# Loads in order of need on one queue, three normalisations moved from ScalarE to VectorE, new hand-written orders, and an output product padded from 32 to 128 rows

## The chip, the cores and the metric

The kernel runs on one core of a Trainium2 chip. The metric is the device time of one execution in microseconds. A change of under 0.5% is about what a measurement of this kernel cannot tell from none.

## The reference, cut to what matters

The input x has 8 sequences of 1024 tokens with 128 channels, in float32. Four sublayers follow each other, and each has a layer norm ahead of it and one behind it:

```
x = x + layernorm(attn(layernorm(x)))        # phase A: 16 heads of 8 channels
x = x + layernorm(channel_mix(layernorm(x))) # phase B
x = x + layernorm(recurrence(layernorm(x)))  # phase C: 32 states
x = x + layernorm(moe(layernorm(x)))         # phases R and X: 8 experts of 176, top 2, and a shared one of 352

# phase A, linear attention over 512 tokens with 32 random features per head
q, k, v = split(x @ w_qkv.T);  q, k = rope(q), rope(k)
phi(t) = exp(sorf(t) - sum(t*t)/2) / sqrt(32)
out = (phi(q) @ (phi(k).T @ v)) / max(phi(q) @ sum(phi(k)), eps);  y = out @ w_out.T
# phase B: xr, xk mix a token with the one before it (sequences of 1024)
y = sigmoid(xr @ W_r) * (square(relu(xk @ W_k)) @ W_v)
# phase C
lam = sigmoid(u @ Wl.T + bl);  h_t = lam_t * h_(t-1) + (u @ Wb.T)_t;  y = h @ Wc.T + u * Dp
# phases R and X
scores = softmax(x @ gate_w.T); the best two, scaled to sum 2.5, weigh
silu(x @ w_gate_e) * (x @ w_up_e) @ w_down_e; the shared expert is added
```

## The kernel before

The tokens are cut into 16 blocks of 512 (four tiles of 128). The residual `xres` stays in SBUF for the whole run. A phase of a block begins with the statistics of the layer norm on VectorE (DVE, `bn_stats` L198, `bn_aggr` L158), a power of -1/2 on GpSimd (POOL, `root`, L166 to L171), the normalisation itself on ScalarE (ACT, `normalise_act`, four instructions of 128x128, L222) and four transposes on TensorE (PE, L230). It ends with the same statistics of its result, `apply` on ACT and the addition to `xres` on POOL (L250).

Phase A makes q, k and v (L313, L322), copies them from PSUM (`k_lin`, `q_lin`, L482), swaps neighbouring channels by a DMA of the queue of SyncE (SP, `a_swap_sp`, `swapped`), finishes the rotation on DVE (L421 to L427), and makes keys (L338, L341) and queries (L380, L383), states and outputs. Phase C scans 32 states along the tokens (`hs`, 32 partitions) and multiplies them by `wc_sb` (`c_out_pe`, L718). Phase R computes the scores of the experts (`r_scores_dve`, L818, L820; `r_top_dve` up to L856, which writes the combination weights `cexp`). Phase X takes 14 chunks of 128 hidden channels: for each `x_hidden_pe` issues three products for the gate (L905 to L907) and three for the up half (L910 to L912) with the weights split in two float32r parts (by `split_hi_act` on ACT, L976, and `split_lo_pool` on POOL); `silu` on ACT (L945), the product on DVE (L960, `gu`), the weighing on POOL (L972), and `x_down_pe` (L928).

Five engines run their own instruction lists, and no scheduler stands behind them: the order of the calls is written by hand for each engine in `fill()`, in `steady(i)`, which runs for i from 0 to 11, and in `drain()`. Phases of different blocks lie beside each other: while phase X works on one block, A, B, C and R work on the blocks after it. Semaphores keep the data in order, and a wait holds back all that stands behind it on its engine. Before the first phase X (`x_hidden_pe(pe, 0, 0)`) the fill has little but dependent work. PSUM banks are handed on by name: bank 0, for one, is used by the scores of R, and the next keys cannot write it until `r_scores_dve` has read it.

The loads are issued by two engines: SP issues block 0 of x, the constants, the weights of A, blocks 1 and 2 and the small weights of B, C and R; ACT issues, ahead of its first calculation, the gate weights `wg`, the down weights `wd` in two pieces and blocks 3 to 15 of x. The up weights `wu` follow on SP into the same staging tile as `wg`.

Of the kernel before, what the change touches and what calls it, by code (L numbers as in the profile page):

```python
# [52 lines left out]
def build(nc, x, wqkv, wout, consts, s1c, s23, scl, wr, wk, wv, mu, wlb, bl, wc, dp, gate, wg, wu, wd, out):  # L53
    ctx = ExitStack()
    with ctx:
# [21 lines left out]
        wc_sb = sb("wc_sb", [NS, D])  # L77
# [9 lines left out]
        warm = sb("warm", [P, NB])  # L87


        l_consts, l_rope = sem("l_consts"), sem("l_rope")  # L90
# [322 lines left out]
        def a_cat_dve(dve, b, n):  # L413
# [3 lines left out]
            if first(b) and n == 0:  # L417
                dve.wait_ge(l_rope, 16)
# [230 lines left out]
        lam, bu, hs = sb("lam", [NS, TB]), sb("bu", [NS, TB]), sb("hs", [NS, 2, TB])  # L649
# [47 lines left out]
        def c_scan_dve(dve, b):  # L697

            par = b % 2
            dve.wait_ge(c_th, b + 1)  # L700
            after(dve, c_h, b)
            for h in range(2):
                dve.tensor_scalar(lam[:, h * HB:(h + 1) * HB], th[h * NS:(h + 1) * NS, :], 0.5, 0.5,
                                  ALU.mult, ALU.add).then_inc(c_lam, 1)
            dve.wait_ge(c_lam, 2 * b + 2)
            dve.wait_ge(c_bu, b + 1)
            after(dve, C.y, b - 1)
            dve.tensor_tensor_scan(hs[:, par, :], lam[:, :], bu[:, :],
                                   hs[:, 0, TB - 1:TB] if par else 0.0, ALU.mult, ALU.add).then_inc(c_h, 1)
# [205 lines left out]
        def x_down_pe(pe, b, k):  # L915
            j = ORDER[k]
            if b == 0 and k == 0:
                after(pe, l_down, 2 * 16)
# [82 lines left out]
        def load_x(eng, b0, b1, done):  # L1001
            eng.dma_start(xres[:, b0 * TB:b1 * TB].rearrange("p (c t d) -> p (c t) d", c=b1 - b0, t=TPB),
                          x[b0:b1].rearrange("c (t p) d -> p (c t) d", p=P)).then_inc(done, 16)
# [5 lines left out]
        def _(sp):  # L1009
            load_x(sp, 0, 1, l_x[0])  # L1010
            sp.dma_start(cst[:, 0:C_COS], consts[:, 0:C_COS]).then_inc(l_consts, 16)
            sp.dma_start(wqkv_sb[:, :], wqkv).then_inc(l_consts, 16)
            sp.dma_start(cst[:, C_COS:C_N], consts[:, C_COS:C_N]).then_inc(l_rope, 16)
# [4 lines left out]
            load_x(sp, 1, 2, l_x[1])  # L1018
            load_x(sp, 2, 3, l_x[2])
            for dst, src in ((wr_sb, wr), (wk_sb, wk), (wv_sb, wv), (mu_sb, mu)):  # L1020
                sp.dma_start(dst[:, :], src).then_inc(l_mix, 16)
            for dst, src in ((wlb_sb, wlb), (bl_sb, bl), (wc_sb, wc), (dp_sb, dp), (gate_sb, gate)):
                sp.dma_start(dst[:, :], src).then_inc(l_rec, 16)
            def load_up():
# [3 lines left out]
            def store(b):  # L1028
                sp.wait_ge(X.xa, b + 1)
                sp.dma_start(out[b:b + 1, :, :].rearrange("c (t p) d -> p (c t) d", p=P),  # L1030
                             blk(xres, b).rearrange("p (t d) -> p t d", t=TPB)).then_inc(s_out, 16)

            def fill():
                a_swap_sp(sp, 0, 0)
                a_swap_sp(sp, 0, 1)
                a_swap_sp(sp, 1, 0)
                a_swap_sp(sp, 1, 1)
                a_swap_sp(sp, 2, 0)
                a_swap_sp(sp, 2, 1)
                a_swap_sp(sp, 3, 0)  # L1040
                load_up()
                a_swap_sp(sp, 3, 1)
# [5 lines left out]
            def steady(i):  # L1048
                if has(i + 6):
                    a_swap_sp(sp, i + 6, 0)  # L1050
                if has(i - 2):
                    store(i - 2)
                if has(i + 6):
# [15 lines left out]
        def _(pool):  # L1069
            pool.memset(mhalf[:, :], -0.5).then_inc(s_prep, 1)  # L1070
            pool.memset(ones[:, :], 1.0).then_inc(a_ones, 1)
# [3 lines left out]
            def fill():  # L1075
# [4 lines left out]
                split_lo_pool(pool, 0)  # L1080
                root(pool, A.mv, A.rs, na.m, na.r, na.n, 4)
                root(pool, A.ymv, A.yrs, nya.m, nya.r, nya.n, 0)
                add_residual(pool, A, 0, tmpa)
                root(pool, Bp.mv, Bp.rs, nb.m, nb.r, nb.n, 0)
                root(pool, A.ymv, A.yrs, nya.m, nya.r, nya.n, 1)
# [6 lines left out]
                root(pool, A.mv, A.rs, na.m, na.r, na.n, 5)  # L1092
                root(pool, A.ymv, A.yrs, nya.m, nya.r, nya.n, 2)
                c_skip_pool(pool, 0)
                add_residual(pool, A, 2, tmpa)
                root(pool, Bp.ymv, Bp.yrs, nyb.m, nyb.r, nyb.n, 1, 4 * LN_EPS)
                root(pool, C.ymv, C.yrs, nyc.m, nyc.r, nyc.n, 0)
                root(pool, Bp.mv, Bp.rs, nb.m, nb.r, nb.n, 2)
                root(pool, A.mv, A.rs, na.m, na.r, na.n, 6)
                add_residual(pool, Bp, 1, tmpb)  # L1100
                add_residual(pool, C, 0, tmpc)
                root(pool, C.mv, C.rs, ncx.m, ncx.r, ncx.n, 1)
# [3 lines left out]
                root(pool, C.ymv, C.yrs, nyc.m, nyc.r, nyc.n, 1)  # L1106
# [4 lines left out]
                add_residual(pool, C, 1, tmpc)  # L1111
                root(pool, C.mv, C.rs, ncx.m, ncx.r, ncx.n, 2)
                root(pool, A.mv, A.rs, na.m, na.r, na.n, 7)

            def steady(i):
                if has(i + 1):
                    root(pool, R.mv, R.rs, nr.m, nr.r, nr.n, i + 1)
                if has(i - 2):
                    add_residual(pool, X, i - 2, tmpx)
                if has(i + 2):  # L1120
                    c_skip_pool(pool, i + 2)
                if has(i):
                    x_chunk_pool(pool, i, 3)
                if has(i - 1):
                    root(pool, X.ymv, X.yrs, nx.m, nx.r, nx.n, i - 1)
                if has(i + 4):
                    root(pool, A.ymv, A.yrs, nya.m, nya.r, nya.n, i + 4)
                if has(i):
                    x_chunk_pool(pool, i, 4)
                if has(i + 2):  # L1130
                    root(pool, C.ymv, C.yrs, nyc.m, nyc.r, nyc.n, i + 2)
                if has(i):
                    x_chunk_pool(pool, i, 5)
                if has(i + 4):
                    add_residual(pool, A, i + 4, tmpa)
                if has(i):
                    x_chunk_pool(pool, i, 6)
                    x_chunk_pool(pool, i, 7)
                if has(i + 3):
                    root(pool, Bp.ymv, Bp.yrs, nyb.m, nyb.r, nyb.n, i + 3, 4 * LN_EPS)  # L1140
                if has(i + 4):
                    root(pool, Bp.mv, Bp.rs, nb.m, nb.r, nb.n, i + 4)
                if has(i):
                    x_chunk_pool(pool, i, 8)
                if has(i + 3):
                    add_residual(pool, Bp, i + 3, tmpb)
                if has(i):
                    x_chunk_pool(pool, i, 9)
                if has(i + 2):
                    add_residual(pool, C, i + 2, tmpc)  # L1150
                if has(i):
                    x_chunk_pool(pool, i, 10)
                    x_chunk_pool(pool, i, 11)
                if has(i + 8):
                    root(pool, A.mv, A.rs, na.m, na.r, na.n, i + 8)
                if has(i + 3):
                    root(pool, C.mv, C.rs, ncx.m, ncx.r, ncx.n, i + 3)
                if has(i):
                    x_chunk_pool(pool, i, 12)
                    x_chunk_pool(pool, i, 13)  # L1160

            def drain():
                root(pool, R.mv, R.rs, nr.m, nr.r, nr.n, 13)
                c_skip_pool(pool, 14)
                add_residual(pool, X, 10, tmpx)
                root(pool, X.ymv, X.yrs, nx.m, nx.r, nx.n, 11)
                x_chunk_pool(pool, 12, 3)
                x_chunk_pool(pool, 12, 4)
# [974 lines left out]
```

## Time and profile before

| what | value |
|---|---|
| three runs | 917.08, 917.8, 920.57 us; median 917.8 us |
| profiled execution | 923.32 us, of which the span is 921.5 us |
| PE busy | 848.8 us, 92% of the span |
| DVE, ACT, POOL busy | 621.2, 594.3, 566.4 us |
| mean granted clock of TensorE | 0.97 |

The span is what the profiler records of the program; the profiled execution has its own time, 1.8 us more, and is 5.5 us above the median. The page gives a busy time and share for each engine, and then the places where an engine stood idle with the instruction that ended the wait. A share is a mean over stages that differ: the first 170 us are unlike the rest.

### The profile page before, as it was taken

How to read it: one execution, taken by the hardware profiler on the slowest of the kernel's cores; microseconds unless marked ns; L12 is line 12 of the kernel's file. 1: busy time of each engine (PE TensorE's matmuls, PEld its weight loads, DVE VectorE, ACT ScalarE, POOL GpSimd, SP SyncE). 2: the span in 40 equal slices, each digit the busy share in tenths (PEclk: the TensorE clock that was granted, in tenths of full speed). 3: DMA queues.
4: the chain of work that ended last, by engine and by line, in shares of the span. 5: the costliest groups of instructions: out<-in, count | busy, mean ns of one | idle time of the engine just before them, and what ended most of it. 6: DMA issues, size and time to landing. Idle time of an engine off the chain costs nothing.

```text
span 921.5 us, 20198 instructions
## 1 busy us (share of the span) xinstructions
PE 848.8 (92%) x7172; PEld 681.2 (74%) x7172; DVE 621.2 (67%) x1983; ACT 594.3 (64%) x1243; POOL 566.4 (61%) x777
## 2 busy tenths in 40 slices
PE   2567767999999999999999999999999999999995
PEld 1445445687878878787878878787878788888885
DVE  2356656868778786868778786868686766664352
ACT  2456676666676766677676866676776766755242
POOL 1144484385775758485775759483866676856555
PEclk9898877999999999999999999999999999999998
DMA  9401000000000001000000000000000000000001
GB/s 262 121 25 52 24 12 24 1 13 13 13 13 24 14 1 36 1 24 14 24 13 25 13 7 31 2 24 13 24 25 1 12 2 12 12 1 13 1 1 35
DMA packets 21093, 22.55 MB, mean 24 GB/s; under 512 B 2432, under 2 KB 14848, under 8 KB 20864
## 3 DMA queue, kind: packets, MB, share of 16 engines
q1 hardware_dynamic: 17376, 16.05, 5.4%
q10 hardware_dynamic: 3616, 5.21, 2.0%
q8 instruction: 57, 0.93, 0.4%
q14 instruction: 44, 0.36, 0.1%
HBM read 8.67 MB, written 4.19 MB: 14 GB/s over the span
## 4 chain that ended last, share of the span: by engine, by line
PE 87%; ACT 4%; POOL 2%; issue 2%; DVE 1%; DMA 1%; ACTq 1%; SPq 0%; POOLq 0%; DVEq 0%
PE bank L928 22%; PE bank L905 7%; PE bank L907 6%; PE bank L906 6%; PE bank L910 6%; PE bank L911 6%; PE bank L912 6%; PE bank L230 3%; PE bank L313 3%; PE bank L380 2%; PE bank L718 2%; PE bank L393 2%; PE bank L609 2%; PE bank L338 2%; PE bank L398 2%
## 5 line engine op out<-in xcount | busy, mean ns | idle before, releaser
L972 POOL TENSOR_TENSOR wstage<-gu,cw 128x512 f32<-128x512 f32 x176 | 224.2, 1283 | 152.3 <-DVE gu L960 109.9
L945 ACT ACTIVATE sil<-bank 128x512 f32<-128x512 f32 (+1 forms) x224 | 133.6, 596 | 162.8 <-PE bank L907 158.3
L928 PEld LDWEIGHTS bank<-wd_sb,wstage 128*128 128x128 f32 (+1 forms) x1792 | 222.7, 191 | 18.3 <-issue 5.5
L928 PE MATMUL bank<-wd_sb,wstage 128*128 128x128 f32 (+1 forms) x1792 | 228.4, 275 | 0.0
L960 DVE TENSOR_TENSOR gu<-bank,sil 128x512 f32<-128x512 f32 x176 | 118.6, 685 | 130.6 <-POOL wstage L972 63.7
L905 PE MATMUL bank<-xh,wg_lo 128*128 128x512 f32 (+1 forms) x224 | 107.5, 480 | 0.0
L907 PE MATMUL bank<-xh,wg_hi 128*128 128x512 f32 (+1 forms) x224 | 88.5, 395 | 0.0
L906 PE MATMUL bank<-xl,wg_hi 128*128 128x512 f32 (+1 forms) x224 | 88.3, 394 | 0.0
L910 PE MATMUL bank<-xh,wu_lo 128*128 128x512 f32 (+1 forms) x224 | 88.3, 394 | 0.0
L911 PE MATMUL bank<-xl,wu_hi 128*128 128x512 f32 (+1 forms) x224 | 88.2, 394 | 0.0
L912 PE MATMUL bank<-xh,wu_hi 128*128 128x512 f32 (+1 forms) x224 | 88.1, 394 | 0.0
L458 DVE RECIPROCAL dx<-bank 128x512 f32<-128x512 f32 x16 | 53.7, 3357 | 3.1 <-PE bank L393 3.0
L905 PEld LDWEIGHTS bank<-xh,wg_lo 128*128 128x128 f32 (+1 forms) x224 | 42.1, 188 | 14.4 <-issue 10.7
L911 PEld LDWEIGHTS bank<-xl,wu_hi 128*128 128x128 f32 (+1 forms) x224 | 41.8, 187 | 10.5
L910 PEld LDWEIGHTS bank<-xh,wu_lo 128*128 128x128 f32 (+1 forms) x224 | 41.6, 186 | 10.5
L912 PEld LDWEIGHTS bank<-xh,wu_hi 128*128 128x128 f32 (+1 forms) x224 | 41.6, 186 | 10.2
L907 PEld LDWEIGHTS bank<-xh,wg_hi 128*128 128x128 f32 (+1 forms) x224 | 41.6, 186 | 9.9
L166 POOL TENSOR_SCALAR nr_n<-nr_m 128x4 f32<-128x4 f32 x16 | 7.5, 471 | 63.8 <-DVE nr_m L158 63.7
L906 PEld LDWEIGHTS bank<-xl,wg_hi 128*128 128x128 f32 (+1 forms) x224 | 42.3, 189 | 4.5 <-issue 2.4
L338 PE MATMUL bank<-fl,k_lin 32*128 32x128 f32 x512 | 31.5, 319 | 14.9 <-issue 5.9
L510 ACT ACTIVATE kphi<-bank 128x512 f32<-128x512 f32 x64 | 32.9, 599 | 18.7 <-PE bank L341 18.7
L960 DVE TENSOR_TENSOR wstage<-bank,sil 128x512 f32<-128x512 f32 (+1 forms) x48 | 31.6, 678 | 18.2 <-ACT sil L945 9.0
(190 smaller groups left out, 1896.6 us busy)
## 6 DMA issues: line engine op xcount, KB each, us to landing
swapped<-k_lin SPq DMA_DIRECT2D x32, 128.0 KB, 2.1
swapped<-q_lin SPq DMA_DIRECT2D x32, 128.0 KB, 2.0
out<-xres SPq DMA_DIRECT2D x16, 256.0 KB, 2.5
cst<-consts SPq DMA_DIRECT2D x1, 1024.0 KB, 8.2
wstage<-wg ACTq DMA_DIRECT2D x1, 880.0 KB, 8.0
wstage<-wu SPq DMA_DIRECT2D x1, 880.0 KB, 4.9
wd_sb<-wd ACTq DMA_DIRECT2D x1, 832.0 KB, 10.8
xres<-x SPq DMA_DIRECT2D x3, 256.0 KB, 9.3
```

Source lines behind the costliest of these rows:

```text
L338: pe.matmul(banks[FB[g]][:, c], k_lin[r, c], fl[r, :, :], start=True, stop=False)
L458: dve.reciprocal(den[:, :], banks[0][:, :]).then_inc(a_den, 1)
L905: pe.matmul(banks[g][0:m, :], wg_lo[:, c], xh[:, par, :], start=True, stop=False)
L906: pe.matmul(banks[g][0:m, :], wg_hi[:, c], xl[:, par, :], start=False, stop=False)
L907: pe.matmul(banks[g][0:m, :], wg_hi[:, c], xh[:, par, :], start=False, stop=True).then_inc(x_g, 1)
L910: pe.matmul(banks[u][0:m, :], wu_lo[:, c], xh[:, par, :], start=True, stop=False)
L911: pe.matmul(banks[u][0:m, :], wu_hi[:, c], xl[:, par, :], start=False, stop=False)
L912: pe.matmul(banks[u][0:m, :], wu_hi[:, c], xh[:, par, :], start=False, stop=True).then_inc(x_u, 1)
L928: ins = pe.matmul(banks[4][:, i * P:(i + 1) * P], src[:, i * P:(i + 1) * P], wd_sb[0:m, j, :], start=(k == 0 and i == 0), stop=True, skip_ ...
L945: act.activation(sil[0:m, k % 2, :], banks[gate_bank(k)][0:m, :], ACT.Silu).then_inc(x_sil, 1)
L960: dve.tensor_tensor(dst, banks[up_bank(k)][0:m, :], sil[0:m, k % 2, :], ALU.mult).then_inc(x_gu, 1)
L972: pool.tensor_tensor(gc[:, k % 3, :], gu[:, j % 2, :], cw[:, par, :], ALU.mult).then_inc(x_gc, 1)
```

## The change

Five things are changed together. **Layout:** the host lays x, out and `wd` out so that what one partition loads or stores is contiguous in memory. **Loads:** SP issues all of them, in the order of need; x comes a block at a time (`load_x`), from block 4 on each behind a wait for the block before it, between the swaps of phase A; the rotation tables come in two halves with a semaphore each; `wg`, `wd` and `wu` stand behind swaps of blocks 2 and 3. ACT issues none, and runs one Exp on a scrap column first. **Normalisations:** those of B, C and R run on DVE (`normalise`, four `tensor_scalar` of 128x128) and no longer on ACT; those of A stay on ACT. **Orders:** the lists of all five engines are written anew, and the chunks of phase X of block 0 and the first of block 1 stand in `fill()`. **Output product of C:** `wc_sb` and `hs` have 128 partitions, of which 96 hold zeros, and the product contracts over all of them; `hs` is zeroed on POOL at the start.

```
-        wc_sb = sb("wc_sb", [NS, D])
+        wc_sb = sb("wc_sb", [P, D])
...
-        lam, bu, hs = sb("lam", [NS, TB]), sb("bu", [NS, TB]), sb("hs", [NS, 2, TB])
+        lam, bu, hs = sb("lam", [NS, TB]), sb("bu", [NS, TB]), sb("hs", [P, 2, TB])
...
-            dve.tensor_tensor_scan(hs[:, par, :], lam[:, :], bu[:, :],
+            dve.tensor_tensor_scan(hs[0:NS, par, :], lam[:, :], bu[:, :],
...
+        def load_x(sp, b, done):
+            sp.dma_start(blk(xres, b), blk(x, b)).then_inc(done, 16)
...
         def _(sp):
-            load_x(sp, 0, 1, l_x[0])
+            load_x(sp, 0, l_x[0])
             sp.dma_start(cst[:, 0:C_COS], consts[:, 0:C_COS]).then_inc(l_consts, 16)
             sp.dma_start(wqkv_sb[:, :], wqkv).then_inc(l_consts, 16)
-            sp.dma_start(cst[:, C_COS:C_N], consts[:, C_COS:C_N]).then_inc(l_rope, 16)
+            load_x(sp, 1, l_x[1])
+            sp.dma_start(rope_part(cst, 0), rope_part(consts, 0)).then_inc(l_rope[0], 16)
...
+            def load_next(b):
+                if b > 3:
+                    sp.wait_ge(l_x[3], 16 * (b - 3))
+                if b > 2:
+                    load_x(sp, b, l_x[3])
...
                 a_swap_sp(sp, 0, 0)
                 a_swap_sp(sp, 0, 1)
+                load_next(3)
...
                 a_swap_sp(sp, 2, 1)
+                load_gate()
                 a_swap_sp(sp, 3, 0)
+                a_swap_sp(sp, 3, 1)
+                load_down()
                 load_up()
-                a_swap_sp(sp, 3, 1)
...
             pool.memset(mhalf[:, :], -0.5).then_inc(s_prep, 1)
+            pool.memset(hs[:, :, :], 0.0).then_inc(c_zero, 1)
...
-            act.dma_start(wstage[:, :], wg).then_inc(l_gate, 16)
-            act.dma_start(wd_sb[:, 0:NJ - 1, :],
...
-            act.dma_start(wd_sb[0:LAST, NJ - 1, :], wd[(NJ - 1) * P:HF, :]).then_inc(l_down, 16)
...
+            act.activation(warm[:, NB:NB + 1], mhalf[:, 0:1], ACT.Exp)
...
-                normalise_act(act, Bp, nb, 2, xnb)
...
+                normalise(dve, Bp, nb, 2, xnb)
...
-        "wc": np.asarray(L1_attn_Wc).T,
+        "wc": np.pad(np.asarray(L1_attn_Wc).T, ((0, P - NS), (0, 0))),
```

**The head of ACT.** Before, this is what stands at the start of ACT's list, ahead of and behind the first normalisation of block 0 (`xna`); `wstage` takes `wg`, and `xres<-x` is blocks 3 to 15:

```order
L1237 DMA wstage<-wg 128x1760
L1238 DMA wd_sb<-wd 128x13x128
L1240 DMA wd_sb<-wd 96x128
L1002 DMA xres<-x 128x52x128
L222 ACT_TABLE_LOAD
L222 ACTIVATE xna<-xres,na_r 128x128 x4
L976 ACTIVATE wg_hi<-wstage 128x1760
L469 ACTIVATE xta<-bank 128x512
L482 ACTIVATE k_lin<-bank 128x512
```

Now the same place on ACT reads so, with one line in between for the table and the scrap column:

```order
L1265 ACT_TABLE_LOAD
L1265 ACTIVATE warm<-mhalf 128x1
L223 ACTIVATE xna<-xres,na_r 128x128 x4
L470 ACTIVATE xta<-bank 128x512
L223 ACTIVATE xna<-xres,na_r 128x128 x4
L483 ACTIVATE k_lin<-bank 128x512
L483 ACTIVATE q_lin<-bank 128x512
L499 ACTIVATE k_sq<-k_lin 128x512
```

The four DMA issues and the splitting of `wg` have left this place.

**DVE around the scores of block 0.** In the last part of the fill DVE had the following before; `yb` is the gated result of B of block 2, `nyb` and `nb` are statistics, and `low`, `ew` are the scores of R of block 0, which free bank 0:

```order
L198 BN_STATS nyc_st<-yc 128x6 x4
L158 BN_AGGR nyc_m<-nyc_st 128x2 x4
L641 SCALAR_TENSOR_TENSOR yb<-rgate,bank 128x512
L198 BN_STATS nyb_st<-yb 128x6 x4
L158 BN_AGGR nyb_m<-nyb_st 128x2 x4
L198 BN_STATS nb_st<-xres 128x6 x4
L158 BN_AGGR nb_m<-nb_st 128x2 x4
L818 TENSOR_REDUCE low<-bank 128x4
L820 TENSOR_TENSOR ew<-bank,low 128x32
```

Now DVE has there:

```order
L428 TENSOR_TENSOR k_lin<-rot,swapped 128x512
L739 TENSOR_TENSOR yc<-bank,ud 128x512
L822 TENSOR_REDUCE low<-bank 128x4
L824 TENSOR_TENSOR ew<-bank,low 128x32
L642 SCALAR_TENSOR_TENSOR yb<-rgate,bank 128x512
L199 BN_STATS nyb_st<-yb 128x6 x4
L159 BN_AGGR nyb_m<-nyb_st 128x2 x4
```

The scores stand ahead of `yb` and its statistics, and no longer behind them.

**DVE in a round of `steady`.** Before, around the last chunks of phase X (`gu`), with statistics of C and the scores between them:

```order
L960 TENSOR_TENSOR gu<-bank,sil 128x512 x3
L198 BN_STATS nc_st<-xres 128x6 x4
L158 BN_AGGR nc_m<-nc_st 128x2 x4
L960 TENSOR_TENSOR gu<-bank,sil 128x512
L818 TENSOR_REDUCE low<-bank 128x4
L820 TENSOR_TENSOR ew<-bank,low 128x32
L960 TENSOR_TENSOR gu<-bank,sil 128x512 x2
```

Now the same stretch holds the normalisations of B (`xnb`) and of C (`xnc`) too:

```order
L199 BN_STATS nc_st<-xres 128x6 x4
L159 BN_AGGR nc_m<-nc_st 128x2 x4
L964 TENSOR_TENSOR gu<-bank,sil 128x512
L211 TENSOR_SCALAR xnb<-xres,nb_r 128x128 x4
L964 TENSOR_TENSOR gu<-bank,sil 128x512
L822 TENSOR_REDUCE low<-bank 128x4
L824 TENSOR_TENSOR ew<-bank,low 128x32
L211 TENSOR_SCALAR xnc<-xres,nc_r 128x128 x4
L964 TENSOR_TENSOR gu<-bank,sil 128x512
L422 TENSOR_TENSOR rot<-q_lin,cst 128x512
```

Two groups of four `tensor_scalar` were put between chunks of X; the group of R stands elsewhere in the round.

## Rows read from the trace of the kernel before

**Rows 1.** Windows of six stages: length, busy (count) of each engine, PEclk, DMA, GB/s.

```profile
0.00:17.25 17.25, 0.00 (x0) 0.03 (x1) 1.54 (x9) 3.42 (x7) 2.14 (x11) 1.00 0.88 253
17.25:32.41 15.16, 7.43 (x24) 4.56 (x25) 6.12 (x26) 5.86 (x10) 3.39 (x8) 0.92 0.92 259
32.41:105.22 72.81, 51.85 (x707) 33.77 (x707) 42.40 (x111) 44.74 (x93) 26.74 (x37) 0.90 0.10 36
105.22:168.84 63.62, 47.30 (x455) 32.65 (x456) 40.99 (x164) 42.01 (x97) 38.50 (x65) 0.76 0.05 18
168.84:911.70 742.86, 742.23 (x5990) 610.15 (x5988) 528.86 (x1668) 496.09 (x1033) 492.69 (x652) 1.00 0.04 14
911.70:921.50 9.80, 0.02 (x1) 0.00 (x0) 1.25 (x8) 2.24 (x5) 2.96 (x5) 0.62 0.09 27
```

**Rows 2.** Timeline of the start: start, length, engine, line, operation, idle before.

```profile
0.72 0.44 SPq L1002 DMA_DIRECT2D xres<-x  x1
...
6.46 0.88 DVE L198 BATCH_NORM_STATS2 na_st<-xres 128x6 f32<-128x128 f32 x4 [6.46 <-DMA wqkv_sb<-wqkv]
...
9.57 0.20 POOL L171 TENSOR_TENSOR na_r<-na_n,na_r 128x4 f32<-128x4 f32 x1
...
15.46 1.65 ACT L222 ACTIVATE xna<-xres,na_r 128x128 f32<-128x128 f32 x4
17.25 1.08 PE L230 MATMUL bank<-cst,xna 128*128 128x128 f32 x4 [17.25 <-ACT xna L222]
```

**Rows 3.** DMA issues: queue, count, size of each, median us to landing.

```profile
swapped<-k_lin SPq DMA_DIRECT2D x32, 128.0 KB, 2.1
out<-xres SPq DMA_DIRECT2D x16, 256.0 KB, 2.5
```

**Rows 4.** Timeline from the first copy of k to the first keys.

```profile
22.00 0.60 ACT L482 ACTIVATE k_lin<-bank 128x512 f32<-128x512 f32 x1 [2.85 <-PE bank L313]
30.23 0.69 DVE L424 TENSOR_TENSOR swapped<-swapped,cst 128x512 f32<-128x512 f32 x1 [6.30 <-DMA swapped<-k_lin]
32.41 0.81 PE L338 MATMUL bank<-fl,k_lin 32*128 32x128 f32 x8 [5.86 <-issue]
```

**Rows 5.** Waits of PE from 105 to 169 us: us in total, times, longest.

```profile
PE bank L338 <- DVE ew L820: 3.8, 1, 3.8
PE bank L230 <- ACT xnb L222: 3.1, 2, 2.8
PE bank L230 <- ACT xna L222: 3.0, 1, 3.0
```

**Rows 6.** Timeline of PE at C's output product, and at two full-row groups.

```profile
302.61 1.95 PE L928 MATMUL bank<-wd_sb,wstage 128*128 128x128 f32 x16
...
304.63 0.39 PE L906 MATMUL bank<-xl,wg_hi 128*128 128x512 f32 x1
...
335.23 1.05 PE L601 MATMUL bank<-wr_sb,xr 128*128 128x128 f32 x8
336.21 1.15 PE L718 MATMUL bank<-wc_sb,hs 32*128 32x128 f32 x8
...
337.63 0.39 PE L906 MATMUL bank<-xl,wg_hi 128*128 128x512 f32 x1
```

**Rows 7.** Output product of C one block earlier, from the same view.

```profile
284.78 1.15 PE L718 MATMUL bank<-wc_sb,hs 32*128 32x128 f32 x8
```

**Rows 8.** DVE's `tensor_scalar` L856: ns min/median/max; a group alone, one beside POOL.

```profile
L856 DVE TENSOR_SCALAR cexp<-mk,low x64: 271/281/1326, 163.7 to 880.5; 128x128 f32<-128x128 f32 x64
...
163.72 0.87 DVE L856 TENSOR_SCALAR cexp<-mk,low 128x128 f32<-128x128 f32 x4
...
316.25 2.51 POOL L972 TENSOR_TENSOR wstage<-gu,cw 128x512 f32<-128x512 f32 x2
316.35 2.89 DVE L856 TENSOR_SCALAR cexp<-mk,low 128x128 f32<-128x128 f32 x4
```

**Rows 9.** Window 300 to 400 us.

```profile
300.00:400.00 100.00, 99.89 (x881) 81.08 (x880) 76.62 (x245) 72.90 (x154) 67.83 (x96) 1.00 0.05 17
```

More of the change, by code:

```diff
@@ L86, in build @@
         mhalf = sb("mhalf", [P, 8])
[L87 to L90 removed]
+        warm = sb("warm", [P, NB + 1])
+        l_consts = sem("l_consts")
+        l_rope = [sem(f"l_rope{i}") for i in range(2)]
         l_x = [sem(f"l_x{i}") for i in range(4)]
@@ L416, in a_cat_dve @@
             pos = par * TB
-            if first(b) and n == 0:
-                dve.wait_ge(l_rope, 16)
+            if b < BPS and n == 0:
+                dve.wait_ge(l_rope[b], 16)
             dve.wait_ge(a_raw, 2 * b + n + 1)
@@ L1136, in steady @@
[L1136 to L1146, printed above, removed]
@@ L1331, in fill @@
-                apply(act, Bp, nyb, 2, yb, tmpb)
-                normalise_act(act, Bp, nb, 3, xnb)
-            def steady(i):
-                if has(i):
-                    r_exp_act(act, i)
+                r_exp_act(act, 0)
+                a_keys_act(act, 5)
+                apply(act, Bp, nyb, 2, yb, tmpb)
+                normalise_act(act, A, na, 6, xna)
+                a_query_act(act, 4)
+                b_shift_act(act, 3)
+                x_chunk_act(act, 0, 0)
+                c_front_act(act, 2)
@@ new lines, in steady @@
+                if has(i + 6):
+                    a_y_act(act, i + 6)
+                if has(i + 8):
+                    a_xt_act(act, i + 8)
+                if has(i + 5):
+                    b_key_act(act, i + 5)
+                if has(i + 2):
+                    x_chunk_act(act, i + 2, 3)
+                    x_chunk_act(act, i + 2, 4)
+                if has(i + 6):
+                    apply(act, A, nya, i + 6, ya, tmpa)
+                if has(i + 5):
+                    b_gate_act(act, i + 5)
@@ new lines, in fill @@
+                normalise(dve, Bp, nb, 4, xnb)
+                r_stats_dve(dve, 2)
+                normalise(dve, C, ncx, 3, xnc)
+            def steady(i):
+                if has(i):
+                    x_chunk_dve(dve, i, 13)
+                if has(i + 6):
+                    a_cat_dve(dve, i + 6, 1)
+                if has(i + 1):
+                    r_top_dve(dve, i + 1)
+                if has(i + 6):
+                    a_state_dve(dve, i + 6)
+                if has(i + 6) and (i + 6) % 2:
+                    a_mask_dve(dve, i + 6)
+                if has(i + 4):
+                    b_mix_dve(dve, i + 4)
+                if has(i + 1):
+                    x_chunk_dve(dve, i + 1, 0)
+                if has(i):
+                    x_ystats_dve(dve, i)
@@ L2018, in drain @@
+                if has(i + 5):
+                    normalise(dve, Bp, nb, i + 5, xnb)
+                if has(i + 1):
+                    x_chunk_dve(dve, i + 1, 12)
+                if has(i + 2):
+                    r_scores_dve(dve, i + 2)
+                if has(i + 4):
+                    normalise(dve, C, ncx, i + 4, xnc)
+            def drain():
                 x_chunk_dve(dve, 12, 13)
+                r_top_dve(dve, 13)
+                normalise(dve, R, nr, 14, xnr)
                 x_chunk_dve(dve, 13, 0)
+                x_ystats_dve(dve, 12)
```

1117 lines of the change are left out of this document (571 added, 546 removed).

## The prediction

> **What bounds the kernel now.** I read the windows first, cut where TensorE's behaviour changes [rows 1]. From 168.84 us, where the first chunk of phase X starts, to 911.70 us PE is busy 742.23 of 742.86 us at a granted clock of 1.00. No engine can make that stretch shorter except by giving PE less to do; what can be won elsewhere lies ahead of it. There PE is idle 17.25 us in the first window, 15.16 - 7.43 = 7.73 us in the second, 72.81 - 51.85 = 20.96 us in the third and 63.62 - 47.30 = 16.32 us in the fourth: 62.3 us in all. The tail of 9.80 us (last statistics, last addition, last store) is the same work before and after, and I cost it at nothing. In the fourth window the mean clock is 0.76: the two levels are 1.2 and 2.4 GHz, so part of that window ran at the lower one.
>
> Then the timeline of the start, to see what the 17.25 us are. Block 0 of x is issued at 0.72 and its statistics start at 6.46; the power on POOL ends at 9.57 + 0.20 = 9.77; but the normalisation on ACT starts only at 15.46 [rows 2]. Nothing it needs was missing for those 5.7 us: ACT stood behind its four DMA issues, as its order shows. In the next view the copy of k ends at 22.00 + 0.60 = 22.60 and the swapped k is used at 30.23, 7.63 us later [rows 4], while a swap takes 2.1 us in the median [rows 3]. The DMA engines are busy to 0.88 and 0.92 in these windows [rows 1]: the swap travels with the bulk loads.
>
> Last the waits of PE from 105 to 169 us: three of them, 3.8, 3.1 and 3.0 us, are over half of the 16.32 us [rows 5].
>
> **The change, part by part.** All sums go against the profiled execution's own 923.3 us; the median of the runs is 5.5 us lower, and I take that off at the end.
>
> *Start, -13.1 us.* x of block 0 is first in the queue as before, but no loads of ACT run beside it and its pieces are longer. A store of the same 256 KB takes 2.5 us to land [rows 3]; with the issue, 0.72 + 0.44 + 2.5 = 3.7 us [rows 2]; I take 4.0. Statistics to the end of the power took 9.77 - 6.46 = 3.31 us and the four normalisations 1.65 us [rows 2]: 4.0 + 3.3 + 1.7 = 9.0 us in place of 17.25 for the first transposes, -8.2. The Exp on a scrap column takes the table load out of this chain as well. The swap then lands 2.1 us after an issue of some 0.5 us, which is 2.7 in place of 7.63, -4.9. Together -13.1: first keys at 19.3 and no longer at 32.41 [rows 4]. (The splitting of `wg`, which also leaves the place ahead of the first copy, I cost at nothing: PE's transposes lie beside it.) Lower bound of the gain: if the loads, now all on one queue, hold the swap as before, only 8.2. The zeroing of `hs` stands on POOL ahead of a power that waits for 5 us anyway, and costs nothing; without that cover it would be about one pass over 1024 columns, some 2.5 us by the two POOL products of 512 columns in 2.51 us [rows 8].
>
> *The three waits of the fill, -9.9 us, and +1.0 for what is late next.* The scores of block 0 stood on DVE behind the gate of B of block 2 and its statistics, and PE waited 3.8 us for bank 0; in the new order they stand ahead of it. The 3.1 us were for a normalisation of B on ACT behind an `apply`, which is now a DVE step. The 3.0 us were for a normalisation of A of block 5 on ACT behind copies and an `apply`, which now stands earlier. I count all three as gone [rows 5] and give back 1.0 us: the next work on these chains is due soon after, since VectorE now has 0.9 to 2.9 us more per group in the same stretch [rows 8]. Bounds: 0 (another wait of the same length takes each place) and the whole idle time of the window, 16.3 us. The 20.96 us of the third window I leave at nothing: they are many short waits of a dependent chain, and the new order does not shorten the chain.
>
> *Clock, -2.9 us.* At 0.76, PE's 47.30 busy us hold 47.30 x 0.24 = 11.4 us that full clock would not need. PE with fewer gaps should spend less time at the lower level; I take a quarter. Bounds 0 and 11.4.
>
> *C's output product, -5.3 us.* Its eight matmuls contract over 32 rows, and are longer than their neighbour of 128 rows: from the start of B's product at 335.23 to the second product of X at 337.63 there are 2.40 us, eight plus eight matmuls and one of X. Two groups of eight on full rows and one of X, between 302.61 and 304.63, take 2.02 us [rows 6]. The difference is 0.38 us for each block, and 14 blocks' products (blocks 2 to 15) lie in the stretch where PE never waits: 14 x 0.38 = 5.3. No row shows a 128-row product of these operands; the bounds are 0 and 5.3. The value is nearest to the row of the full-row groups, since the padded product has their form.
> The Trainium skill (TensorEngine Tiling (Array Packing), Key Properties) says that a change of tiling mode, not of the tile alone, drains TensorE; by it the loss sits at the two edges of the group, the padding removes both, and the term would be the whole 5.3 us. The trace agrees so far as the group with 32 rows is the longer one, by 0.38 us.
>
> *Normalisations on VectorE, +3.0 us.* Three groups of four `tensor_scalar` 128x128 a block move from ACT to DVE. The nearest row is L856, the same operation and size: 0.87 us a group alone, 2.89 beside a POOL product [rows 8]. DVE is busy 76.6 of 100 us in the loaded stretch [rows 9], and a block lasts 336.21 - 284.78 = 51.4 us [rows 6, 7], so 39.4 us of a block are taken. Three groups add 2.6 to 8.7: 42 to 48 of 51.4. DVE stays under PE. But B's and C's groups now lie between chunks of phase X: what queues behind them is the next `gu`, for which POOL waits, and behind it the down product on PE. The cover is the distance of a chunk, 51.4 / 14 = 3.7 us; one group fits even at 2.89, two in succession do not when both meet POOL. I take 0.2 us a block, 14 x 0.2 = 3. Bounds: 0 and 1 us a block, 14 us.
> The Trainium skill (GPSIMD Engine Reference, Key points) says that GpSimd shares its SBUF interfaces with VectorE, with contention against DVE instructions in a two-port mode or with two SBUF inputs; it speaks against loading DVE with this work while POOL weighs the chunks. The trace agrees: one group went from 0.87 to 2.89 us. By the rule every group would pay that, and the rest of this term is the rival below.
>
> Sum: 923.3 - 13.1 - 9.9 + 1.0 - 2.9 - 5.3 + 3.0 = 896.1 for an execution like the profiled one, and 5.5 less for the median, 890.6: **891 us**.
>
> **The rivals.** *Only the start is won* (about 902 us): new waits take the place of the three, the clock stays, half of the product's gain comes. 923.3 - 13.1 - 2.65 - 5.5 = 902.1. For it: the fill is a chain of dependent steps, and 21 us of its idle time have no single cause. Against: each of the three waits has its own cause in an order that is gone.
> *Contention in the long stretch* (about 902): 14 us in place of 3, 891 + 11, the rest as forecast. For it: 2.89 against 0.87 [rows 8]. Against: DVE at 77% has room [rows 9], ACT is freed of three groups of 1.65 us a block [rows 2].
> *The fill gets much better* (about 876): all of the clock's 11.4 and a third of the 21 us of the third window. 891 - 8.5 - 7 = 875.5. For it: chunks of phase X now stand in the fill and can cover waits of the other phases. Against: a chunk of block 0 needs R of block 0, which ends the longest chain.
> *The padded product brings nothing* (896): 891 + 5.3. For it: no row of this form. Against: [rows 6].
> *Slower:* PE waits for DVE in every block of the long stretch. B's and C's normalisations, the scores and the statistics of C stand between three chunks; if the chunks' bank handover has no slack there, each block loses up to two contended groups, 2 x 2.89 = 5.8 us, and 14 blocks 81 us. It decides from the point where the loss eats the gain: the terms without the +3 are 30.2 us, so 30.2 / 14 = 2.2 us a block for no change, and 2.5 for slower by 0.5%. At 3 us a block the time is 891 - 3 + 42 = 930. Against: a contended group was seen only beside two POOL products back to back, and what stands behind it is due 3.7 us later.
>
> **How the numbers follow.** Chances: the forecast 0.54 (its own range 878 to 902: the start's lower bound, 5.2 us, the waits' and the clock's bounds in part, and stalls of 0 to 0.6 us a block), only the start 0.13, contention 0.12, a much better fill 0.10, nothing from the product 0.04, start alone and contention together (913) 0.03, slower 0.04. The likeliest gives 891; the range for 8 in 10 is 870 to 907, which leaves out the two last cases, the far ends of contention and a fill better than 876. A change under 0.5%, 4.6 us, is about what a measurement of this kernel cannot tell from none: faster means below 913.2. That gives 0.93 for faster, 0.03 for the same and 0.04 for slower.
>
> **What would show it.** Right: first transposes near 9 us and first keys near 19; swaps landing 2 to 3 us after their issue from the first on; no wait of PE of 3 us for the scores, for `xnb` or for the A normalisation of block 5; first chunk of X 25 to 30 us earlier; from C's product a distance of about 2.0 us over the same sequence of groups; the new `tensor_scalar` groups at 0.9 to 2.9 us and PE's idle time in the long stretch under 4 us. Wrong: the start still held by loads (a swap over 5 us), new waits of PE for DVE's `xnb` or `xnc` in the fill, waits of PE for `gu` or `wstage` in each block, or a first chunk held by `wu`, which is now the last of the three big weight loads on the queue of the swaps.

## The result, and the profile after

The changed kernel takes 908.17 us in the median of four runs (902.82 to 909.81), against 917.82 us: a ratio of 0.9879, 95% interval 0.9834 to 0.9925. It is faster, by 9.65 us; the forecast was 891, 26.8 us less than before, and its range ended at 907. The profiled execution took 907.66 us, its span is 905.9 us.

The windows of the changed kernel, cut at the same events as [rows 1]: first transposes, first keys, first chunk of phase X, end of TensorE's work (length, then busy time and count of PE, PEld, DVE, ACT and POOL, granted clock, DMA share, GB/s):

```profile
0.00:8.81 8.81, 0.00 (x0) 0.03 (x1) 2.50 (x16) 3.13 (x6) 3.21 (x13) 1.00 0.67 200
8.81:18.28 9.47, 8.20 (x24) 4.62 (x25) 4.32 (x15) 4.05 (x9) 1.47 (x3) 1.00 0.36 117
18.28:151.03 132.75, 93.15 (x1157) 63.03 (x1158) 94.25 (x283) 76.13 (x160) 64.37 (x97) 0.88 0.16 54
151.03:896.35 745.32, 738.46 (x5991) 604.34 (x5991) 568.27 (x1856) 435.30 (x873) 508.75 (x660) 1.00 0.05 17
896.35:905.90 9.55, 0.00 (x0) 0.00 (x0) 1.25 (x8) 2.24 (x5) 2.96 (x5) 0.76 0.07 27
```

The same cut of before, its third and fourth windows of [rows 1] taken as one:

```profile
32.41:168.84 136.43, 99.15 (x1161) 66.42 (x1162) 83.39 (x274) 86.74 (x190) 65.23 (x101) 0.83 0.08 27
```

Read stage by stage. To the first keys: 18.28 in place of 32.41 us, 14.1 won. From there to the first chunk of X, which I call the fill below: 132.75 in place of 136.43, 3.7 won; but TensorE's idle time in it is 132.75 - 93.15 = 39.6 us, and was 37.3. The long stretch behind the first chunk: 745.32 in place of 742.86, 2.5 lost, with PE busy 738.46 in place of 742.23 and idle 6.9 us in place of 0.6. The tail, 9.5 against 9.8, is the same. So the start came as forecast, and the other two stages did not.

The waits of PE in the fill of the changed kernel (total, times, longest):

```profile
PE bank L354 <- ACT kphi L511: 6.0, 3, 2.4
PE bank L339 <- ACT k_sq L499: 4.1, 3, 1.7
PE bank L617 <- ACT kact L633: 3.7, 2, 1.8
PE bank L231 <- DVE xnb L211: 3.6, 3, 2.1
PE bank L602 <- DVE ot_sb L463: 3.1, 1, 3.1
PE bank L610 <- DVE xk L595: 2.9, 2, 1.5
```

The three waits of [rows 5] are gone: no wait for the scores, none for the normalisation of A in the fill, and those for B's are 2.1 us at most. The time they took is spread over waits for other things, some of them for VectorE's normalisations (`xnb`), which the prediction had listed among the signs that it was wrong.

The waits of PE behind the first chunk:

```profile
PE bank L339 <- DVE ew L824: 5.8, 8, 0.8
PE bank L909 <- ACT xs L574: 0.8, 1, 0.8
```

One wait makes the loss: the keys wait for the scores, 0.7 us in a round. The timeline of VectorE at one of the eight:

```profile
240.37 0.69 DVE L964 TENSOR_TENSOR gu<-bank,sil 128x512 f32<-128x512 f32 x1
240.97 1.38 DVE L211 TENSOR_SCALAR xnb<-xres,nb_r 128x128 f32<-128x128 f32 x4
242.28 0.68 DVE L964 TENSOR_TENSOR gu<-bank,sil 128x512 f32<-128x512 f32 x1
242.88 0.17 DVE L822 TENSOR_REDUCE low<-bank 128x4 f32<-128x32 f32 x1
243.09 0.19 DVE L824 TENSOR_TENSOR ew<-bank,low 128x32 f32<-128x32 f32 x1
```

and of TensorE beside it:

```profile
239.52 0.27 PE L812 MATMUL bank<-cst,lgt 128*128 128x128 f32 x1
242.39 0.40 PE L916 MATMUL bank<-xh,wu_hi 128*128 128x512 f32 x1
243.54 0.50 PE L339 MATMUL bank<-fl,k_lin 32*128 32x128 f32 x8 [0.75 <-DVE ew L824]
```

The logits that the scores read are ready at 239.79 us (L812). VectorE comes to them at 242.88, behind a chunk, the moved normalisation of B (1.38 us) and another chunk. The keys need bank 0, which the scores free at 243.28.

### The profile page after: what moved, and what is told of

It reads as the page before. It is cut to its first block, busy times and chain, and to the rows that moved or that the text cites. A ratio compares the mean times of both kernels' runs of the same rounds, so it can differ in the third digit from the quotient of the medians.

```text
span 905.9 us, 20224 instructions
## 1 busy us (share of the span) xinstructions
PE 839.8 (93%) x7172; PEld 672.0 (74%) x7172; DVE 670.6 (74%) x2175; ACT 520.9 (57%) x1051; POOL 580.8 (64%) x778
## 3 DMA queue, kind: packets, MB, share of 16 engines
q1 hardware_dynamic: 12736, 21.32, 6.9%
## 4 chain that ended last, share of the span: by engine, by line
PE 77%; DVE 6%; POOL 5%; issue 3%; ACT 2%; POOLq 0%; DVEq 0%; ACTq 0%
PE bank L932 21%; PE bank L909 5%; PE bank L911 5%; PE bank L915 5%; PE bank L916 5%; PE bank L910 5%; PE bank L914 5%; PE bank L231 3%; POOL xres L251 3%; PE bank L314 2%; PE bank L381 2%; PE bank L602 2%; PE bank L617 2%; PE bank L339 2%; PE bank L409 2%
## 5 line engine op out<-in xcount | busy, mean ns | idle before, releaser
L976 POOL TENSOR_TENSOR wstage<-gu,cw 128x512 f32<-128x512 f32 x176 | 228.3, 1306 | 49.1 <-PE bank L932 39.3
L932 PEld LDWEIGHTS bank<-wd_sb,wstage 128*128 128x128 f32 (+1 forms) x1792 | 220.2, 191 | 18.3 <-issue 8.5
L964 DVE TENSOR_TENSOR gu<-bank,sil 128x512 f32<-128x512 f32 x176 | 120.5, 685 | 109.8 <-PE bank L916 56.8
L167 POOL TENSOR_SCALAR nx_n<-nx_m 128x4 f32<-128x4 f32 x16 | 3.8, 234 | 103.2 <-DVE nx_m L159 103.0
L167 POOL TENSOR_SCALAR nya_n<-nya_m 128x4 f32<-128x4 f32 x16 | 4.4, 278 | 86.9 <-DVE nya_m L159 86.8
L519 ACT ACTIVATE qphi<-bank 128x512 f32<-128x512 f32 x64 | 33.0, 602 | 38.7 <-PE bank L384 38.7
```

What stands on the lines that cost most here:

```text
L932: ins = pe.matmul(banks[4][:, i * P:(i + 1) * P], src[:, i * P:(i + 1) * P], wd_sb[0:m, j, :], start=(k == 0 and i == 0), stop=True, skip_ ...
L964: dve.tensor_tensor(dst, banks[up_bank(k)][0:m, :], sil[0:m, k % 2, :], ALU.mult).then_inc(x_gu, 1)
L976: pool.tensor_tensor(gc[:, k % 3, :], gu[:, j % 2, :], cw[:, par, :], ALU.mult).then_inc(x_gc, 1)
```

## The experiments

Stages are named as above: start (to the first keys), fill, and long stretch. Each time is a median with its ratio to the runs of the kernel before on the same chip, and its 95% interval. The runs are from three chips, on which the kernel before took 919.34, 918.36 and 919.42 us, so the ratios are what to compare.

**The loads alone.** The kernel before with the layout, the loads and the Exp of the changed kernel; SyncE's list is the changed kernel's but for the places of the loads from block 7 on, and the splitting of `wg` moves back on ScalarE and GpSimd, since it lands later:

```
-                split_hi_act(act, 0)          # behind normalise_act(act, A, na, 0, xna)
+                split_hi_act(act, 0)          # behind normalise_act(act, Bp, nb, 0, xnb)
-            act.dma_start(wstage[:, :], wg).then_inc(l_gate, 16)
+            act.activation(warm[:, NB:NB + 1], mhalf[:, 0:1], ACT.Exp)
...
```

> The kernel before with the loads alone changed (layout, all loads on SyncE by need, Exp on a scrap column; the splitting of the gate weights moves behind the first normalisation of B, since they land later). Theory: the start is worth 14 us and nothing behind it takes it back, so the first chunk of X starts near 155 in place of 168.84 and the time is about 904 us; the three waits of 3.8, 3.1 and 3.0 us stay. Rival: the fill is a chain that gives the gain back, then the first chunk starts at 160 or later and the time is 910 to 915 us.

912.02 us, 0.9926 (0.9913 to 0.994), 7.3 us less than its own runs of before (919.34); the first chunk starts at 156.85, first keys at 21.32. In the profiles 11.1 us of the start are won and 0.9 in the fill, and 0.9 are lost in the long stretch. So the first chunk came near the theory's 155, and the time where the rival had it. Against the median the gain is less than in the profiles, since the profiled execution of before was one with a long fill: see the next run.

**The 128-row product alone,** on the kernel before (the diff is the part of the change on `wc_sb` and `hs`).

> The kernel before with the output product of C over 128 rows alone. Theory: 0.3 to 0.4 us a block, 14 blocks, 4 to 5 us less, about 913 us, and the length from the first chunk of X to the last product goes from 742.9 to 738 us. Rival: the padding brings nothing, 918 us.

912.34 us, 0.9931 (0.9915 to 0.9947). Its long stretch:

```profile
162.92:900.64 737.72, 737.09 (x5990) 608.31 (x5988) 529.18 (x1669) 495.85 (x1033) 492.61 (x652) 1.00 0.04 14
```

737.72 against 742.86: 5.1 us, as forecast. Its fill, which but for two products is the one of before:

```profile
31.35:162.92 131.57, 94.50 (x1161) 63.14 (x1162) 82.98 (x273) 86.92 (x190) 65.92 (x101) 0.86 0.08 28
```

131.57 us in place of 136.43, at a clock of 0.86 in place of 0.83. TensorE's idle time is the same (37.1 and 37.3); nearly all of the 4.9 us is busy time of the same 1161 instructions. So two fills of nearly one list can differ by 5 us from one execution to the next. Long stretches differ less: 742.86 and 743.71 with the old orders and 32 rows (before, loads alone), 737.72 to 738.25 in three profiles with the old orders and 128 rows, 744.54 to 747.15 in three with the rounds of the changed kernel.

**The product over 32 rows again,** in the changed kernel (the reverse of that diff).

> The changed kernel with the output product of C over 32 rows again. Theory: 4 to 5 us more than the changed kernel, about 912.5 us. Rival: no change, 908 us.

914.59 us, 0.9933 (0.991 to 0.9957); long stretch 750.08 against 745.32: 4.8 us, the same from the other side within the spread just given.

**The scores ahead of the normalisation of B,** in the rounds of the changed kernel:

```
                 if has(i + 1):
                     x_chunk_dve(dve, i + 1, 11)
+                if has(i + 2):
+                    r_scores_dve(dve, i + 2)
                 if has(i + 5):
                     normalise(dve, Bp, nb, i + 5, xnb)
                 if has(i + 1):
                     x_chunk_dve(dve, i + 1, 12)
-                if has(i + 2):
-                    r_scores_dve(dve, i + 2)
```

> The changed kernel with the scores of R ahead of the normalisation of B on VectorE in each round of steady. Theory: the keys' waits for the scores (0.7 us in each round, 5.8 us in the records, more where records are missing) go and the time falls by 6 to 9 us to about 900; the normalisation of B is 0.4 us later and its transposes come 8 us behind it. Rival: the wait moves to the transposes of B or to the next chunk, and the time stays at 908.

905.22 us, 0.984 (0.9807 to 0.9874); the runs lie between 899.23 and 910.25, and the profiled one is the shortest. The long stretch fell by 2.9 us to 742.38; less than half of what was expected. A wait of 0.33 us was left at the keys. In its timeline it ends when chunk 12 is done on VectorE: chunk 12 reads bank 2, the keys write banks 2, 5, 0 and 6, and the chunk still stood behind the normalisation.

**The scores and chunk 12 ahead of it:**

```
-                if has(i + 5):
-                    normalise(dve, Bp, nb, i + 5, xnb)
-                if has(i + 1):
-                    x_chunk_dve(dve, i + 1, 12)
                 if has(i + 2):
                     r_scores_dve(dve, i + 2)
+                if has(i + 1):
+                    x_chunk_dve(dve, i + 1, 12)
+                if has(i + 5):
+                    normalise(dve, Bp, nb, i + 5, xnb)
```

> The changed kernel with the scores of R and chunk 12 of phase X ahead of the normalisation of B on VectorE in each round. Theory: the keys wait for two banks, one freed by the scores and one by chunk 12; with both ahead of the normalisation the idle time of TensorE behind the first chunk of X falls from 6.9 to under 2 us (with the scores alone ahead it was 3.9), and the stretch from 745.3 to 740 us; time 902 to 903. Rival: the normalisation, now later, makes the transposes of B or the next chunks wait, and the stretch stays at 742 or more.

903.03 us, 0.9833 (0.981 to 0.9855). Its long stretch:

```profile
151.71:890.78 739.07, 738.06 (x5991) 604.17 (x5991) 565.69 (x1856) 434.93 (x873) 508.25 (x660) 1.00 0.05 17
```

The stretch is 6.2 us shorter than the changed kernel's, and idle 1.0 us in place of 6.9: 5.9 us of idle time were the place of four `tensor_scalar` in VectorE's list. The rival, a wait moved on, falls.

**Old orders, new loads, 128-row product:** all of the change that is neither an order nor a moved normalisation, on the kernel before.

> The kernel before with the loads and the 128-row product, but with its old orders and all normalisations on ScalarE. Theory: the new orders and the move of the normalisations bring nothing on the whole, since the fill's idle time on TensorE (37 to 40 us) was the same in every kernel so far; so this one is no slower than the changed kernel: 900 to 907 us. Rival, the forecast's own terms: the orders are worth 9 us in the fill, and this one is slower than the changed kernel by 5 us or more, 913 us.

907.49 us, 0.9886 (0.9863 to 0.9909): the same time as the changed kernel (0.9879). Its stages are 21.40 to the first keys, then

```profile
21.40:157.84 136.44, 95.82 (x1162) 63.61 (x1162) 87.05 (x273) 88.48 (x191) 66.34 (x101) 0.85 0.16 54
157.84:896.07 738.23, 737.71 (x5990) 607.94 (x5987) 529.00 (x1669) 496.20 (x1033) 493.95 (x652) 1.00 0.05 16
```

The changed kernel reaches its first chunk 6.8 us earlier (151.03 against 157.84) and loses 7.1 us behind it (745.32 against 738.23). As they stand, the new orders with the moved normalisations bring nothing on the whole; the gain measured is that of the loads and of the padding. With the one group two places later (the run above: 0.9833, 0.981 to 0.9855, on the same chip) they do bring something, about 4.5 us.

**The fill's normalisations on ScalarE again** (B of blocks 0 to 2, C of 0 and 1, R of 0), in the changed kernel:

```
-                normalise(dve, Bp, nb, 2, xnb)
+                normalise_act(act, Bp, nb, 2, xnb)       # ahead of apply(act, C, nyc, 0, yc, tmpc)
...
```

> The changed kernel with the normalisations of B of blocks 0 to 2, of C of blocks 0 and 1 and of R of block 0 on ScalarE again, at places of ScalarE's list ahead of where their result is used; the rest stays. Theory A, VectorE's extra load in the fill made the new waits: the stretch from the first keys to the first chunk of X falls from 132.8 to 129 us or less, time 904. Theory B, the fill is one long chain and a few collisions with GpSimd: 131 to 135 us, time 907 to 910.

911.22 us, 0.9919 (0.9901 to 0.9937), fill 137.02 us: longer than either theory had it. The gain of theory A did not come: on ScalarE, at the places that I chose, the same six groups did not shorten the fill, which is 4.3 us longer (within the spread of fills), and waits of 3.5, 3.3 and 3.2 us for ScalarE's normalisations of C, B and A stand in it. Whether better places on ScalarE would have shown a cost of VectorE's extra load is not shown.

**The split subtraction in four pieces.** In the chain of waits of the changed kernel's fill one step stands out; on VectorE, and beside it on GpSimd:

```profile
88.02 0.75 DVE L593 SCALAR_TENSOR_TENSOR xr<-dx,mu_sb,xs 128x512 f32<-128x512 f32 x1
88.69 4.43 DVE L595 SCALAR_TENSOR_TENSOR xk<-dx,mu_sb,xs 128x512 f32<-128x512 f32 x1
93.22 3.36 DVE L459 RECIPROCAL dx<-bank 128x512 f32<-128x512 f32 x1
...
88.64 3.93 POOL L985 TENSOR_TENSOR wu_lo<-wstage,wu_hi 128x1760 fp32r<-128x1760 f32 x1 [2.40 <-ACT wu_hi L980]
```

Two instructions of one kind take 0.75 and 4.43 us; the second began 0.05 us behind a subtraction on GpSimd and ended 0.55 us behind it. The edit:

```
-            pool.tensor_tensor(lo[:, :], wstage[:, :], hi[:, :].bitcast(F32), ALU.subtract).then_inc(s_wsplit, 1)
+            for c in range(4):
+                q = slice(c * HF // 4, (c + 1) * HF // 4)
+                ins = pool.tensor_tensor(lo[:, q], wstage[:, q], hi[:, q].bitcast(F32), ALU.subtract)
+            ins.then_inc(s_wsplit, 1)
```

> The changed kernel with the subtraction that splits the gate and up weights on GpSimd (128x1760, 3.9 us) cut in four pieces. Theory: the mixing step of B on VectorE, which took 4.43 us in place of 0.75 beside that subtraction and lies on the chain that ends at the first chunk of X, is held by one piece at most (under 2 us); the fill is 2 to 4 us shorter and the time 904 to 906. Rival: the collision is off the chain or moves to another step, no change, 908.

904.96 us, 0.9859 (0.9837 to 0.988), fill 131.15 us. The same place in it:

```profile
89.38 1.63 DVE L595 SCALAR_TENSOR_TENSOR xk<-dx,mu_sb,xs 128x512 f32<-128x512 f32 x1
...
88.82 5.31 POOL L987 TENSOR_TENSOR wu_lo<-wstage,wu_hi 128x440 fp32r<-128x440 f32 x4 [1.89 <-ACT wu_hi L980]
```

The step is held for 0.9 us and no longer 3.7. The fill is 1.6 us shorter, less than expected, and by itself the time does not stand clear of the changed kernel's interval; the next run shows what the pieces are worth.

**Both edits that helped,** the pieces and the later normalisation of B.

> The changed kernel with both edits that helped: the split subtraction in four pieces, and the scores and chunk 12 ahead of the normalisation of B. Theory: the two are in different stages and add: fill near 131 us, stretch behind the first chunk near 739 to 740 us, time 899 to 901. Rival: the four pieces cost in the long stretch what they gain in the fill (its stretch read 747.2 against 745.3 in that kernel), time 903.

899.37 us (898.01 to 899.78), 0.9786 (0.9768 to 0.9804): clear of the later normalisation alone (0.9833, 0.981 to 0.9855), from which it differs by the four pieces only: they are worth about 4 us. It is clear of both kernels of this study too. Its fill is 130.29 us (133.37 with the later normalisation alone), its long stretch 739.51 us: the gains are in different stages and add. In the profiled execution of this one the mixing step began 0.15 us ahead of the subtraction and was not held at all (0.74 us), as in the run of the scores, where the subtraction is in one piece:

```profile
88.71 0.75 DVE L595 SCALAR_TENSOR_TENSOR xk<-dx,mu_sb,xs 128x512 f32<-128x512 f32 x1
...
88.86 4.38 POOL L985 TENSOR_TENSOR wu_lo<-wstage,wu_hi 128x1760 fp32r<-128x1760 f32 x1 [2.68 <-ACT wu_hi L980]
```

**More work in the gaps,** on the kernel of the run before:

```
+            def keep(n):
+                bank_pe(pe, 4)
+                for _ in range(n):
+                    pe.matmul(banks[4][:, 0:384], ident, wqkv_sb[:, 0:384], start=True, stop=True)
...
+                keep(3)
                 b_value_pe(pe, 1)
```

> The kernel of the run before in this set, with 45 extra matmuls of 128x384 on TensorE at fifteen places of the fill where it waits (their results are overwritten and never read). Theory of the clock: the same work in the fill took 89.9 to 96.1 us of TensorE as the mean clock went from 0.92 to 0.85; work in the gaps keeps the clock up, the mean clock of the fill rises above 0.95, and the fill is 3 us shorter or more, 896 to 898. Rival: the clock is not what holds the chain, or the extra work delays it: no change or up to 10 us longer.

903.18 us, 0.9834 (0.9815 to 0.9854), slower by 3.8 us. Its fill:

```profile
18.75:154.04 135.29, 113.00 (x1248) 69.80 (x1248) 91.00 (x279) 76.21 (x160) 65.23 (x103) 0.97 0.15 53
```

The clock did rise, from 0.88 to 0.97, and the fill became 5.0 us longer. The extra matmuls cost more than the clock gave back. What the clock alone would give, this run cannot tell, since the two came together.

**One of the three waits by itself.** Old orders, new loads, 128-row product, and on VectorE:

```
+                r_scores_dve(dve, 0)
                 b_gate_dve(dve, 2)
                 b_stats_dve(dve, 3)
-                r_scores_dve(dve, 0)
```

> The old orders with the new loads and the 128-row product, and the scores of block 0 ahead of the gate of B of block 2 on VectorE: one of the three waits that the forecast counted as gone is taken away by itself. The forecast's step: the wait of about 4 us for the scores goes and the fill is 4 us shorter (907.5 to 903.5). Theory of the chain: what stands behind the wait is late for other reasons too, another wait takes its place, and the time moves by less than 1.5 us.

910.19 us, 0.9902 (0.9882 to 0.9922), against 907.49 without the edit. From the waits of PE in the fill, without it:

```profile
PE bank L339 <- DVE ew L824: 4.8, 1, 4.8
PE bank L231 <- ACT xnb L223: 3.9, 1, 3.9
```

and with it:

```profile
PE bank L231 <- ACT xnb L223: 7.5, 2, 4.7
PE bank L354 <- ACT vals L504: 4.4, 2, 3.6
PE bank L602 <- DVE xr L593: 3.7, 1, 3.7
```

The wait of 4.8 us is gone, and the fill is no shorter: 139.29 us in place of 136.44. The 4 us of the forecast's step did not come; the ratios differ by 0.0016, about 1.5 us, and their intervals overlap. The waits for `vals` and `xr` are not the edit's: in the trace they end at 88.93 and 73.49 us, more than 50 us ahead of the scores, and the fill was already 1.6 us late when the logits came (143.89 against 142.25). What the edit did stands behind the logits. On TensorE, without it:

```profile
147.27 0.81 PE L339 MATMUL bank<-fl,k_lin 32*128 32x128 f32 x8 [4.75 <-DVE ew L824]
151.00 0.73 PE L231 MATMUL bank<-cst,xnb 128*128 128x128 f32 x4
```

and with it:

```profile
145.60 0.50 PE L339 MATMUL bank<-fl,k_lin 32*128 32x128 f32 x8 [1.43 <-ACT k_sq L499]
152.33 1.12 PE L231 MATMUL bank<-cst,xnb 128*128 128x128 f32 x4 [4.67 <-ACT xnb L223]
```

Counted from the start of the logits (L812), the keys begin at 1.7 us in place of 5.0. The transposes of B, which had no wait, now have one of 4.67 us: ScalarE's normalisation, which they need, begins at 6.7 us and without the edit began at 6.9. They start at 8.4 in place of 8.8, and the first chunk of X at 16.7 in place of 15.6. The wait moved one step on, with its length.

## Why the prediction was wrong

The forecast was 896.1 us for an execution like the profiled one, and 907.66 came: 11.6 us too low, 8.1 in the fill and 4.7 in the long stretch, less 1.0 that the start gave above its term and 0.2 in the tail. The other 6.0 us of the miss against the median are the step from the profile to the median.

**Start, -13.1: right.** Measured -14.1: first transposes at 8.81 (9.0 forecast), first keys at 18.28 (19.3). The steps came as forecast too: the statistics of x began at 3.60 us (4.0 taken), and the swapped k was used 2.6 us after its copy ended (2.7). The loads alone gave 11.1 in the profile. Of the other 3.0, half lies ahead of the first transposes: with the loads alone VectorE's statistics began at 5.07, behind a wait for constants and weights that its new list has later. The other half lies between transposes and keys, where the orders differ as well.

**The three waits, -9.9 and +1.0, and the clock, -2.9: the step of the waits failed.** Together -11.8; measured -3.7. The fill is TensorE's idle time and its busy time, and the two terms can be read apart so far. Idle time, where the waits should have given -8.9, went from 37.3 to 39.6: 2.3 more. Against the old orders with the same loads and the same product (40.6) it is 1.0 less. The waits did go, as the prediction said, but a wait's length is not what its removal is worth. The idle time of the fill was 39.1 with the loads alone, 37.1 with the product alone, 35.8 in the best kernel, and 35.8 to 42.8 in the twelve profiles without extra matmuls. Taking away one of the three by itself showed why: a wait of 4.75 us went, and one of 4.67 us came at the next transposes, since the normalisation that they need came only 0.2 us earlier. For the other two waits the same is inferred from the idle time, and not tested one by one. I had left the 21 us of the third window at nothing for this reason, and should have treated the waits the same way: the +1.0 given back should have been 8.9 by the run with the same loads, and 12.2 by the kernel before. (The 3.1 us of [rows 5] are two waits, the longer of 2.8 us, and not one.) Part of what came back is one collision of 3.7 us on the chain, between VectorE's mixing step and the subtraction on GpSimd.

Busy time, where the clock should have given -2.9, fell by 6.0 us, from 99.15 to 93.15. But 4.7 of these came in the run of the product alone too, with the old orders (94.50). So the new orders cannot be given the clock's gain, and how much of it they made is open.

**C's product, -5.3: right.** 5.1 us on the kernel before, 4.8 in the changed one.

**Normalisations on VectorE, +3.0: the place was right, the mechanism wrong, the size under half.** The long stretch without the padding's gain lost 7.1 us. I had costed contention with GpSimd: groups of 0.9 to 2.9 us. The groups do lie there (1.38 us in the row above), and VectorE stays far below TensorE (568 of 745 us). What TensorE waited for was not a late chunk product but PSUM banks: bank 0 behind the scores, bank 2 behind chunk 12, both queued behind one group. The prediction named the next `gu` as what queues behind the group, and stopped there; the order that it showed had the scores behind the group too, and the same bank 0 had been the subject of one of its three waits. With both ahead of the group 5.9 of the 6.9 us of idle time went.

**The 5.5 us from profile to median: wrong by themselves.** They were taken off as if the changed kernel's profiled execution would lie as far above its median. It lay 0.5 us below. The difference was in the fill of before: 136.4 us in its profile, 131.6 in that of the run with nearly the same list, at a higher clock.

Of the rivals, *only the start is won* (902) had the fill right: new waits for the old ones, though the product's gain came whole. *Contention* named the stretch that lost, with another cause. The two together (913) came nearest, in kind and in time, and had been given 0.03. *Slower* had the right form, PE waiting for VectorE in each round, at 0.5 us a block and not 2.5.

## What to carry to other kernels

Before a wait is counted as a gain, ask what else the waiting engine would wait for a moment later; in the dependent start of this kernel the idle time stayed within 7 us whatever the order, and the one wait that was taken away by itself came back one step later. When work is added to an engine's list, look behind it for everything that frees a buffer, not only for the next link of the main chain: here four small instructions held two banks, and putting them two places later was worth 6 us of the stretch. When a profiled execution is above the median, find the stage it lost that in before taking the difference off a forecast.

## What the runs showed of the hardware

A VectorE instruction with two SBUF inputs that began behind the start of a GpSimd subtraction was held for the whole of it: 4.43 us in place of 0.75 when the subtraction ran in one piece (3.93 us), and 1.63 us when it came in four pieces of some 1.3 us. In two more profiles (the later normalisation, and 32 rows again) it took 4.42 us. When VectorE began first, by 0.15 us in three of the profiles, it took 0.74 or 0.75 us, and the subtraction in one piece was the one to be longer, 4.38 against 3.93 us. The Trainium skill (SBUF — State Buffer, section SBUF: two separate sides) says that the pair of ports which the two share is locked for a whole instruction by whichever starts first; the trace agrees, with these numbers. So a start that differs by 0.2 us between executions decides over 3.7 us of the chain.

TensorE's granted clock in the fill rose from 0.88 to 0.97 with more matmuls in its gaps. The same 1158 or so instructions of the fill took 89.9 us at a mean clock of 0.92 and 96.1 us at 0.85 (the runs with the scores ahead and with 32 rows). Such a difference does show in the time: of the 4.9 us between the fills of the kernel before and of the product alone, 4.7 are busy time, at 0.83 and 0.86. But the matmuls added to raise the clock cost more than they gave: 135.3 us in place of 130.3.

The runs of the changed kernel (902.82 to 909.81 us) go with the clock as well: the shortest had a mean of 0.986, the other three 0.977 to 0.981. Of the six with the scores ahead, the two under 900 us had 0.985 and the longest 0.973. Whether a collision like the one above spreads them, or the clock by itself, is not shown; only profiled executions have a trace.
